# Linear attention in row layout with the feature sums in the same matmul, score matmuls alternating between row halves, and two roundings at other places in ScalarE's queue

### What does this kernel compute?

```python
xn = layernorm(x)                                   # 96 x 1024
q, k, v = xn @ wq.T + bq, xn @ wk.T + bk, xn @ wv.T + bv
q2, k2, v2 = heads(q @ wiq.T + biq), heads(k @ wik.T + bik), heads(v @ wiv.T + biv)
attn = softmax(q2 @ k2^T / 8 + mask(edges))         # 16 heads of 64
gnn = rows(attn @ v2) @ wo.T + bo
# linear attention on ln = layernorm(xn) * g1 + be1, mq/mk/mv = ln @ qkv_w + qkv_b
qf, kf = elu(mq) + 1, elu(mk) + 1
kv = einsum('hnd,hne->hde', kf, mv)                 # 64 x 64 per head
z = kf.sum(over nodes)
y = (qf @ kv) / maximum(qf @ z, 1e-6)
x1 = xn + y @ out_w + out_b
mix = x1 + gelu((layernorm(x1) * g2 + be2) @ w1 + b1) @ w2 + b2
x = x + gnn + mix
# int8 feed-forward: both sides scaled by their absmax / 127 and rounded; 1024 x 1024 rhs
x = x + int8_matmul(layernorm(x), rhs)
```

### What does the change do?

The kv blocks get one column more per head, which multiplies a column of ones beside the values: one matmul then gives both the head's kv and its feature sums. Their diagonal parts are copied into blocks that GpSimd has zeroed, the upper half by VectorE and the lower by ScalarE. A second set of eight matmuls gives numerator and denominator in row layout, so that there is one denominator for each node and head (16 columns). VectorE divides in rows, TensorE transposes the result, between the third and the fourth chunk of q2, and ScalarE and VectorE take high and low parts straight from PSUM, in halves. The score matmuls take heads from the two row halves in turn. ScalarE's rounding of rhs chunk 2 stands after the high weights of unit 31 rather than before the exponentials, and that of chunk 3 after the last high weights rather than before the Gelu table load. Declarations of buffers and the memsets of the mask that is no longer used are cut here.

```diff
@@ -42,7 +42,10 @@
 
 PIECES = tuple((b, c * QUARTER, QUARTER) for c, b in enumerate((2, 3, 0, 1)))
 FFN_BANKS = (6, 7, 2, 3)
+Y_BANKS = (7, 4)
 TPB = KT // 2
+PAIR = 2 * (HD + 1)
+PAIRS = ((0, 3), (3, 6), (6, 8))
 LN_EPS = 1e-5
 ATTN_EPS = 1e-6
 ABSMAX_FLOOR = 1e-12
@@ -156,7 +158,10 @@
         warm = sb("warm", [N, 4])
 
 
-        kf_rows, mv_rows = ln_rows, late[0:N, 0:D]
+        kf_rows = ln_rows
+        mv_ext = late[0:N, 0:KT * PAIR].rearrange("p (j s e) -> p j s e", j=KT, s=2)
+        kv_ext = kvz[:, :, :, :].rearrange("p a b c -> p (a b c)")[:, 0:KT * PAIR].rearrange("p (j e) -> p j e", j=KT)
+        y_rows = late[0:N, 0:D]
         vT, ln_parts = lnT, y_parts
         q2T, k2T, aT = mqT, negT, vT
         a_parts = v_parts
@@ -200,6 +205,10 @@
 
         def tiles(b):
             return bank[b][:, 0:TPB * N].rearrange("p (j n) -> p j n", j=TPB)
+
+        def pairs(b):
+            j0, j1 = PAIRS[b]
+            return bank[4 + b][:, 0:(j1 - j0) * PAIR].rearrange("p (j e) -> p j e", j=j1 - j0)
 
         def col(name, j0, j1):
             return cols_sb[:, COL[name] + j0:COL[name] + j1]
@@ -266,6 +275,8 @@
             pool.wait_ge(ev("xn_tr"), 2)
             pool.dma_start(xn_rows[:, :], row_vectors[4], accum_op=ALU.add).then_inc(ev("xn_outb"), 16)
             pool.dma_start(base_rows[:, :], row_vectors[2], accum_op=ALU.add).then_inc(ev("base"), 16)
+            pool.wait_ge(ev("mk_feat"), 1)
+            pool.memset(kv_ext, 0.0).then_inc(ev("kv_zero"), 1)
             pool.wait_ge(ev("edge_ps"), 1)
             pool.dma_start(rhs_stage[:, 0, :], rhs[0]).then_inc(ev("rhs_full0"), 16)
             pool.wait_ge(ev("kf_rows"), 2)
@@ -377,12 +382,21 @@
             act.dma_start(mvb_rows, row_vectors[1]).then_inc(ev("mv_bias_loaded"), 16)
             act.wait_ge(ev("mq_neg"), 1)
             A.activation(expT[:, :, :], negT[:, :, :], ACT.Exp).then_inc(ev("mq_exp"), 1)
-            drain_T("k", (2, 3), kT, "bk", "kT")
+            act.wait_ge(ev("chunk_done"), chunk_count("k", 1))
+            add_bias((2, 3), 0, kT, "bk", "kT")
+            act.wait_ge(ev("kv_zero"), 1)
+            for b, (j0, j1) in enumerate(PAIRS):
+                act.wait_ge(ev("kv_ps"), b + 1)
+                A.activation(kv_ext[HD:P, j0:j1, PAIR // 2:PAIR], pairs(b)[HD:P, :, PAIR // 2:PAIR], ACT.Copy)\
+                    .then_inc(ev("kv_bottom"), 1)
+            act.wait_ge(ev("chunk_done"), chunk_count("k", 3))
+            add_bias((2, 3), 1, kT, "bk", "kT")
             round_rhs(0)
             act.wait_ge(ev("chunk_done"), chunk_count("q2", 1))
             add_bias((0, 1), 0, q2T, "biq", "q2T")
-            act.wait_ge(ev("yT"), 2)
-            A.activation(y_parts[:, :, 0, 0:N], yT[:, :, :], ACT.Copy).then_inc(ev("y_high"), 1)
+            for h in range(2):
+                act.wait_ge(ev("y_tr"), h + 1)
+                A.activation(y_parts[:, TPB * h:TPB * (h + 1), 0, 0:N], tiles(Y_BANKS[h]), ACT.Copy).then_inc(ev("y_high"), 1)
             high_weights(16, 20)
             act.wait_ge(ev("chunk_done"), chunk_count("q2", 3))
             add_bias((0, 1), 1, q2T, "biq", "q2T")
@@ -393,7 +407,6 @@
             add_bias((0, 1), 0, k2T, "bik", "k2T")
             act.wait_ge(ev("chunk_done"), chunk_count("k2", 3))
             add_bias((0, 1), 1, k2T, "bik", "k2T")
-            round_rhs(2)
             for g in range(4):
                 act.wait_ge(ev("scores_shifted"), g + 1)
                 hs = group_heads(g)
@@ -417,7 +430,7 @@
                     .then_inc(ev("probsT_odd"), 1)
                 high_weights(29 + g // 2, 30 + g // 2)
             high_weights(31, 32)
-            round_rhs(3)
+            round_rhs(2)
             A.activation(warm[:, 1:2], eps[:, :], ACT.Gelu).then_inc(ev("warm"), 1)
             high_weights(32, 34)
             act.wait_ge(ev("chunk_done"), chunk_count("v2", 3))
@@ -430,6 +443,7 @@
             act.wait_ge(ev("aT"), 1)
             A.activation(a_parts[:, TPB:KT, 0, 0:N], aT[:, TPB:KT, :], ACT.Copy).then_inc(ev("a_high"), 1)
             high_weights(36, 40)
+            round_rhs(3)
             A.activation(warm[:, 2:3], eps[:, :], ACT.Sqrt).then_inc(ev("warm"), 1)
             deviation(3)
             act.wait_ge(ev("q8_tr"), 2)
@@ -615,7 +625,14 @@
             features_begin(mqT[:, :, :], negT[:, :, :], "mqT", "mq")
             low_weights(14, 16)
 
-            rows_plus_bias("mv", (0, 1), mvb_rows, mv_rows, "mv_rows")
+            V.memset(mv_ext[:, :, :, HD:HD + 1], 1.0).then_inc(ev("mv_ones"), 1)
+            dve.wait_ge(ev("mv_bias_loaded"), 16)
+            for h in range(2):
+                js = slice(TPB * h, TPB * (h + 1))
+                dve.wait_ge(ev("chunk_done"), chunk_count("mv", 3))
+                V.tensor_tensor(mv_ext[:, js, :, 0:HD], bank[h][0:N, :].rearrange("p (j s e) -> p j s e", j=TPB, s=2),
+                                mvb_rows[:, h * HALF:(h + 1) * HALF].rearrange("p (j s e) -> p j s e", j=TPB, s=2),
+                                ALU.add).then_inc(ev("mv_rows"), 1)
 
             def max_rhs(c):
                 dve.wait_ge(ev(f"rhs_full{c % 2}"), 16 * (c // 2 + 1))
@@ -640,32 +657,29 @@
             max_rhs(0)
             features_end(mqT[:, :, :], expT[:, :, :], "mq")
 
-            dve.wait_ge(ev("z_ps"), 1)
-            V.tensor_copy(z_sb[:, :], bank[6][:, 0:KT]).then_inc(ev("z_sb"), 1)
-            dve.wait_ge(ev("z_sb"), 1)
-            dve.wait_ge(ev("blockm"), 2)
-            V.tensor_tensor(kvz[:, 1, :, :], blockm[:, :].unsqueeze(1).to_broadcast([P, KT, P]),
-                            spread(z_sb[:, :], P), ALU.mult).then_inc(ev("kv"), 1)
-            for h in range(2):
-                dve.wait_ge(ev("kv_ps"), h + 1)
-                V.tensor_tensor(kvz[:, 0, TPB * h:TPB * (h + 1), :], bank[4 + h][:, :].rearrange("p (j n) -> p j n", j=TPB),
-                                blockm[:, :].unsqueeze(1).to_broadcast([P, TPB, P]), ALU.mult).then_inc(ev("kv"), 1)
+            dve.wait_ge(ev("kv_zero"), 1)
+            for b, (j0, j1) in enumerate(PAIRS):
+                dve.wait_ge(ev("kv_ps"), b + 1)
+                V.tensor_copy(kv_ext[0:HD, j0:j1, 0:PAIR // 2], pairs(b)[0:HD, :, 0:PAIR // 2]).then_inc(ev("kv_top"), 1)
             max_rhs(1)
             scale_rhs(0)
 
+            for b, (j0, j1) in enumerate(PAIRS):
+                dve.wait_ge(ev("num_ps"), b + 1)
+                V.tensor_scalar(den[:, 2 * j0:2 * j1].rearrange("p (j s) -> p j s", s=2), pairs(b)[0:N, :, HD:PAIR:HD + 1],
+                                ATTN_EPS, None, ALU.max).then_inc(ev("den"), 1)
+            dve.wait_ge(ev("den"), 3)
+            V.reciprocal(den[:, :], den[:, :]).then_inc(ev("rden"), 1)
+            dve.wait_ge(ev("rden"), 1)
+            for b, (j0, j1) in enumerate(PAIRS):
+                V.tensor_tensor(y_rows[:, j0 * P:j1 * P].rearrange("p (h e) -> p h e", e=HD),
+                                pairs(b)[0:N, :, :].rearrange("p j (s e) -> p (j s) e", s=2)[:, :, 0:HD],
+                                spread(den[:, 2 * j0:2 * j1], HD), ALU.mult).then_inc(ev("y_rows"), 1)
             for h in range(2):
                 js = slice(TPB * h, TPB * (h + 1))
-                dve.wait_ge(ev("den_ps"), h + 1)
-                V.tensor_scalar(negT[:, js, :], tiles(6 + h), ATTN_EPS, None, ALU.max).then_inc(ev("den"), 1)
-            dve.wait_ge(ev("den"), 2)
-            V.reciprocal(negT[:, :, :], negT[:, :, :]).then_inc(ev("rden"), 1)
-            dve.wait_ge(ev("rden"), 1)
-            for h in range(2):
-                js = slice(TPB * h, TPB * (h + 1))
-                V.tensor_tensor(yT[:, js, :], tiles(4 + h), negT[:, js, :], ALU.mult).then_inc(ev("yT"), 1)
-            dve.wait_ge(ev("y_high"), 1)
-            V.tensor_tensor(y_parts[:, :, 1, 0:N], yT[:, :, :], y_parts[:, :, 0, 0:N], ALU.subtract)\
-                .then_inc(ev("y_low"), 1)
+                dve.wait_ge(ev("y_high"), h + 1)
+                V.tensor_tensor(y_parts[:, js, 1, 0:N], tiles(Y_BANKS[h]), y_parts[:, js, 0, 0:N], ALU.subtract)\
+                    .then_inc(ev("y_low"), 1)
             low_weights(16, 24)
             scale_rhs(1)
             dve.wait_ge(ev("xn_outb"), 16)
@@ -928,34 +942,32 @@
             pe.wait_ge(ev("mv_rows"), 2)
             pe.wait_ge(ev("mk_feat"), 1)
             pe.wait_ge(ev("esum"), 1)
-            for j in range(KT):
-                js = slice(j * P, (j + 1) * P)
-                ins = T.matmul(bank[4 + j // TPB][:, (j % TPB) * P:(j % TPB + 1) * P], kf_rows[:, js], mv_rows[:, js],
-                               start=True, stop=True)
-                if j % TPB == TPB - 1:
-                    ins.then_inc(ev("kv_ps"), 1)
-            for j in range(KT):
-                ins = T.matmul(bank[6][:, j:j + 1], kf_rows[:, j * P:(j + 1) * P], ones[0:N, 0:1], start=True, stop=True)
-            ins.then_inc(ev("z_ps"), 1)
+            for b, (j0, j1) in enumerate(PAIRS):
+                for j in range(j0, j1):
```

(51 more changed lines are left out.)

### What does the profiler show before the change?

How to read it: one execution, slowest core, us unless ns; L and a number is a source line. 1 busy time by engine, 2 the same in 40 slices (tenths; PEclk the granted TensorE clock), 3 DMA queues, 4 the chain that set the end, 5 groups by cost and what they waited for, 6 DMA issues and landing times.

```text
span 212.6 us, 3462 instructions
## 1 busy us (share of the span) xinstructions
PE 184.8 (87%) x1366; PEld 167.9 (79%) x1366; DVE 164.0 (77%) x259; ACT 92.0 (43%) x137; POOL 16.9 (8%) x28
## 2 busy tenths in 40 slices
PE   7799999998979999999999979998098920699994
PEld 7799967997859999999988979998076810689753
DVE  3799988459996649758999499968975952877884
ACT  2396725058610010453950911095745149574000
POOL 3008000000210301010000211100000000000002
PEclk9999999999999997999999999999679985589999
DMA  5999999999799994979799899858509560000002
GB/s 164 419 428 401 223 341 368 371 422 347 259 390 413 324 418 168 327 251 341 262 384 378 334 316 367 305 194 333 197 3 325 211 253 0 0 3 0 0 3 74
DMA packets 8706, 54.84 MB, mean 258 GB/s; under 512 B 1362, under 2 KB 1746, under 8 KB 2418
## 3 DMA queue, kind: packets, MB, share of 16 engines
q1 hardware_dynamic: 7296, 48.02, 59.6%
q0 software_dynamic: 1024, 5.77, 9.5%
q10 hardware_dynamic: 372, 0.85, 1.4%
HBM read 53.85 MB, written 0.39 MB: 255 GB/s over the span
## 4 chain that ended last, share of the span: by engine, by line
DVE 43%; PE 39%; ACT 11%; issue 4%; DMA 2%; ACTq 0%; DVEq 0%
PE bank L832 14%; DVE w_lo L482 11%; PE bank L848 5%; PE bank L849 4%; PE bank L850 4%; ACT w_hi L335 3%; DVE ramax L622 3%; DVE rhs_stage L635 3%; DVE junk L560 3%; ACT rhs_stage L341 3%; DVE rinv L633 2%; PE bank L1052 2%; DVE negT L661 2%; ACT rhs_q L343 2%; DVE rhs_stage L638 2%
## 5 line engine op out<-in xcount | busy, mean ns | idle before, releaser
L482 DVE TENSOR_TENSOR w_lo<-ring,w_hi 128x1024 fp32r<-128x1024 f32 (+2 forms) x41 | 46.9, 1191 | 7.7 <-ACT w_hi L335 7.5
L832 PE MATMUL bank<-xnT,ring 128*128 128x96 f32 x384 | 45.9, 282 | 0.2 <-ACT xnT L347 0.2
L832 PEld LDWEIGHTS bank<-xnT,ring 128*128 128x128 f32 x384 | 45.1, 198 | 1.0 <-ACT xnT L347 0.4
L335 ACT ACTIVATE w_hi<-ring 128x1024 fp32r<-128x1024 f32 (+2 forms) x41 | 40.1, 1029 | 11.2 <-DMA ring<-weights 9.6
L848 PE MATMUL bank<-w_hi,v_parts 128*128 128x256 f32 (+1 forms) x48 | 16.5, 344 | 7.1 <-DVE w_lo L482 7.1
L848 PE MATMUL bank<-w_hi,y_parts 128*128 128x512 f32 x48 | 19.4, 405 | 2.6 <-DVE w_lo L482 2.6
L850 PE MATMUL bank<-w_hi,y_parts 128*128 128x512 f32 x48 | 18.8, 391 | 0.0
L849 PE MATMUL bank<-w_lo,y_parts 128*128 128x512 f32 x48 | 18.7, 390 | 0.0
L341 ACT ACTIVATE rhs_stage<-rhs_stage 128x2048 f32<-128x2048 f32 x4 | 7.6, 1910 | 22.6 <-DVE rhs_stage L638 22.6
L848 PEld LDWEIGHTS bank<-w_hi,v_parts 128*128 128x128 f32 x48 | 9.5, 198 | 8.4 <-issue 7.4
L850 PE MATMUL bank<-w_hi,v_parts 128*128 128x256 f32 (+1 forms) x48 | 15.8, 329 | 0.0
(11 more groups left out here) (188 smaller groups left out, 277.9 us busy)
## 6 DMA issues: line engine op xcount, KB each, us to landing
ring<-weights SPq DMA_DIRECT2D x45, 1024.0 KB, 7.0
rhs_stage<-rhs POOLq DMA_DIRECT2D x4, 1024.0 KB, 8.2
x_rows<-row_vectors POOLq DMA_DIRECT2D x2, 384.0 KB, 14.7
x_rows<-x_in SPq DMA_DIRECT2D x1, 384.0 KB, 3.6
xn_rows<-row_vectors POOLq DMA_DIRECT2D x1, 384.0 KB, 9.2
rhs_stage<-row_vectors ACTq DMA_DIRECT2D x1, 384.0 KB, 8.8
rscale<-row_vectors ACTq DMA_DIRECT2D x1, 384.0 KB, 5.3
x_rows<-ln_rows POOLq DMA_DIRECT2D x1, 384.0 KB, 11.4
```

What stands on the lines that cost most here:

```text
L335: A.activation(w_hi[:, u % PART_BUFS, cs], unit(u)[:, cs], ACT.Copy).then_inc(ev("w_high"), 1)
L482: V.tensor_tensor(w_lo[:, u % PART_BUFS, cs], unit(u)[:, cs], w_hi[:, u % PART_BUFS, cs], ALU.subtract).then_inc(ev("w_low"), 1)
L832: ins = T.matmul(tiles(banks[j // TPB])[:, j % TPB, :], slot(w, q)[:, ((j % 2) * KT + k) * P:((j % 2) * KT + k + 1) * P], src[:, k, :], st ...
```

### How fast was the old version?

| | |
|---|---|
| median of 3 runs | 217.27 us (216.16 to 219.12) |
| profiled execution, its own time | 214.35 us |
| span of the profile | 212.6 us |
| TensorE matmul busy | 184.8 us (87%) |
| VectorE busy | 164.0 us (77%) |
| ScalarE busy | 92.0 us (43%) |
| mean granted TensorE clock | 0.942 |
| chain that ended last | VectorE 43%, TensorE 39%, ScalarE 11% |

### What did the forecast say?

Three stretches decide: gapless TensorE in the linear attention, VectorE's queue and its softmax wait on ScalarE, and TensorE's 11.3 us idle. 2.4 + 2.3 + 6.1 = 10.8 us off 217.3 gives 206.5 us, range 203 to 210.5.

### Faster or slower?

The kernel now needs 6.9% less time.

The kernel after takes 201.87 us (median of 4 runs, 200.56 to 204.07), the kernel before in the same comparison 216.72 us (median of 4, 215.49 to 219.12). The ratio is 0.9312, with a 95% interval of 0.9209 to 0.9416. The prediction said 206.5 us and a range from 203 to 210.5: the direction holds, but the gain is larger than the range allows. Medians in this document are over all executions of a kernel, ratios and intervals over those not in a slower state.

The account below looks back on a forecast made before the run.

Parts of the forecast that it names:

- this term: Before the matmul of line 1017, where TensorE idles 11.3 us: rounding chunk 2 in ScalarE's earlier gap starts matmuls sooner, -6.1 us.
- the other one: Softmax: without ScalarE's rounding of chunk 2, table load and exponential end earlier and VectorE stops waiting, -2.3 us.
- the first term, the linear attention: Linear attention, 72 to 104 us: about 2.5 us less TensorE work, output projection near 101.5 instead of 103.9 us, -2.4 us.
- VectorE's big reciprocal: Linear attention on VectorE: 4.95 us reciprocal shrinks to 16 columns, so the output projection is not held up; no separate saving.
- the prediction's other way to end: Late weights and late rounding of chunk 3 delay final deviation and tail's matmuls by 4 us; 4 us or less remain, 213.5 us.
- The alternating score matmuls: Softmax scores: alternating the score matmuls adds little, as they are hidden behind VectorE; no size given.

### Why was the prediction wrong in size and right in direction?

**The main cause of the gain is the order in ScalarE's queue.** With the two roundings moved alone the kernel took 207.13 us against 215.68 us: 8.55 us (interval 6.3 to 9.3, by the ratio) of the some 14 to 15. Before, ScalarE rounded rhs chunk 3 for 3.85 us as soon as VectorE had scaled it (173.1 us), loaded a table (1.28 us), and only then made the high weights for which VectorE stood idle 6.38 us and TensorE 11.3 us. In the kernel after, ScalarE rounds chunk 2 while VectorE scales chunk 3, and TensorE waits 4.9 us. The prediction put this term at 6.1 us, and it measured 6.31. It put the other one, the softmax's first exponentials that no longer stand behind the rounding of chunk 2, at 2.3 us, and it measured 2.56: between the first scores and the first sum of exponentials the lead over the kernel before grew from 4.64 to 7.20 us. The two moves were not run apart; how the gain is split between them is read from the traces.

The Trainium skill (ScalarE: Activation LUTs, What ACT_TABLE_LOAD costs) puts a table switch at 1283 ns for the load and about 1380 ns for a drain. In the trace of the kernel before the load takes 1.28 us and the first exponential follows at once (142.21 to 143.51 us), so only the first part is seen here. The load itself also went off the path: in the kernel after it stands at 127.84 us, ahead of ScalarE's wait of 6.21 us for the shifted scores. The prediction had left it behind them.

**The step that failed is the first term, the linear attention.** The prediction put it at 2.4 us, as TensorE work that leaves; by the traces the output projection, which follows the attention in TensorE's queue, came 4.86 us sooner. The work itself was near: 1.71 (feature sums) + 1.79 (numerator and denominator) - 0.67 (transposes) = 2.83 us. But the stretch before also held 1.71 us in which TensorE ran at 0.50, right behind the one-column sums. The prediction saw a TensorE that was busy without a gap and had no term for its clock, though the 64 records of the next projection took 8.99 us and as many took 7.28 us elsewhere. That slow stretch is gone in the kernel after, where the records take 7.28 us. With 0.30 us by which the stretch happened to start earlier these make up the 4.86 us but for 0.02, and 4.64 us of it were left at the softmax. That is read from the two traces. By its time alone the attention's worth is less certain: with the new attention and the old order in ScalarE's queue the kernel took 212.35 us against 216.00, 3.65 us less, and the interval, 2.3 to 5.6 us, holds both 2.4 and 4.6.

That the clock fell because of the one-column sums is borne out by runs, though not proved. In the kernel after, 32 such one-column records put back made the following 64 records take 8.99 us again, at a clock of 0.53; in the kernel before, sums of 64 columns instead of one, in the same number of records, left it at 1.00 and 7.34 us, though its time was no shorter (216.59 against 215.68 us). Sixteen records of one column put back into the kernel after did not bring the clock down in the execution that was profiled. Of nine kernels' profiles the fall stands in three of the four with one-column records and in none of the five without. The Trainium skill (TensorE: Matmul & The Clock Gate, What's actually happening) says that the clock is set by how busy the engine has been recently. The trace of the kernel before shows no pause that would go with that: TensorE was busy in all of the 3.8 us from 77.2 to 81.0 us while the clock went from 1.00 to 0.50. What stood ahead of the fall were matmuls that moved one column each.

**VectorE's big reciprocal was rightly left out of the sum.** Its 4.95 us became 0.25 us, the most visible saving of the change. With an extra reciprocal of 4.94 us put into the kernel after, the transposes came exactly as long after the kv blocks as without it (21.41 us), and VectorE's wait shrank from 6.15 to 1.46 us instead. The time, 203.11 us against 201.87, agrees within the spread of the runs.

**The late rounding of chunk 3 costs nothing**, as forecast: the prediction's other way to end was that it delays the final deviation, and ScalarE still waits 3.56 us before it (7.30 before).

**The alternating score matmuls** take 1.60 instead of 2.18 us for the same 32 records. They are off the path: VectorE was still scaling chunk 2 and reached the scores 1.8 us after they were done (133.58 against 131.78). No run took it away alone.

**What is left of the miss.** The two traces differ by 13.3 us in their own times (214.35 and 201.06), 2.5 us more than the 10.8 us that were forecast: 1.71 for the clock, 0.43 for the work in the attention, 0.30 for the start, 0.26 and 0.21 in the two terms of ScalarE's queue, less 0.22 twice, lost on the way to the first scores and behind the attention values. The medians differ by 14.85 us, 1.6 us more than the traces, and the kernel before ran at 216.72 us beside the kernel after, 0.55 us under the 217.3 that the forecast started from. The profiled execution of the kernel before was one of its fastest (214.35 us, while its runs went from 214.31 to 221.95 in the later comparisons, with medians of 215.68 and 216.00). Against these medians the gain is 13.8 to 14.1 us. A prediction that takes its savings from one fast profile and the starting time from the median leaves that spread out, and it does not know whether the slow stretches of the other executions go too.

**Whether the parts add up is open.** The roundings alone gave 8.55 us, the attention alone 3.65 us, together 12.2, and both 14.85. By the intervals the sum is 8.6 to 14.9 us and the whole 12.7 to 17.1, so they overlap. In the profile of the attention alone a 1 MB chunk of rhs took 10.6 us to land instead of 6.0 and held VectorE for 2.48 us, though up to there this kernel is the same as the kernel after. Why it lands late in some executions was not found.

### What carries over to other kernels?

Look first for a wait in which one engine's queue holds work that nobody needs yet in front of work that two engines need: moving it cost nothing here and gave 8.55 us, while a reciprocal that became 4.70 us shorter moved nothing in the stretch where it stood. Compare the duration of equal matmul groups along the timeline and check the granted clock where one is longer; a TensorE that is 100% busy can still run at 0.50. And read an experiment in its trace too: sixteen matmuls put back gave a time inside the forecast (204.86 us) while the clock did not fall where it was forecast to.

### What did the runs show of the hardware?

- TensorE's clock went to 0.50 without any idle time, behind matmuls of one column: 64 records took 8.99 instead of 7.28 us. Sixteen such records stood ahead of a fall in two profiles of three, 32 in the one that had them.
- One-column matmul records are hardly cheaper than wide ones: 32 of them took 3.49 us by their starts (78.58 to 82.07), 109 ns each, and sixteen of 64 columns 1.74 us (75.17 to 76.91), also 109 ns. Adding the sum as one more column to a matmul that is there anyway was free: 1.82 us for the kv blocks of 130 columns (73.42 to 75.24), 1.81 for those of 128 (73.72 to 75.53).
- The same v2 work from a standing start took between 6.99 us (before) and 8.42 us (with 32 one-column records put back) from its start to the first transposes, by how long the clock stayed at 0.50. In the parts that the change does not touch, the first 32 projection records took 3.80 us in the kernel after and 6.85 us in the one with sixteen records of 64 columns put back.
- A 1 MB transfer issued at the same time (116.33 and 116.42 us) landed in 6.0 us in one kernel and 10.6 us in another that is the same up to there. Over all nine profiles it took from 6.0 to 11.6 us.
